# Channels-on-rows loads for every second row of x, and a normalisation moved behind the matmuls, in the first stage of a two-layer metaformer

## The chip, the cores and the metric

One Trainium2 chip, all 8 cores, one program. The video is split so that each core holds 4 of a clip's 8 frames as its own (OWN = 4) and reads all 8 for the mixing over time. The metric is the device time in microseconds of the slowest core; the kernel before takes 644.85 us (median of 3 runs, 644.45 to 645.11).

## The reference, cut to what matters

```
x = x + conv(ln_c(x))          # layer 0: focal modulation, below
x = x + ffn(ln_t(x))           # fp8/fp16-rounded two-layer MLP, 96 -> 384 -> 96
x = x + gate(ln_c(x))          # layer 1: 5x5 depthwise gate
x = x + ffn(ln_t(x))

# conv, with z = (x - mean) / sqrt(var + eps) over the 96 channels
xt  = z @ w_ft + b_ft          # 8 frames of a position: context 96 + 3 gates
ctx = gelu(conv over time 3), gelu(conv over time 5), gelu(mean over time); sum of ctx * gate
mod_t = that @ w_ht + b_ht
q, ctx, gates = split(z @ w_f + b_f)       # 96 + 96 + 3
ctx = gelu(3x3), gelu(5x5), gelu(mean over the frame); sum of ctx * gate
mod = that @ w_h + b_h
out = (q * mod * mod_t) @ w_proj + b_proj
```

x has 32 frames of 56 x 56 positions and 96 channels, float32.

## The kernel before

Five stages follow each other. A: normalise x and make q, the spatial context and the context over time. B: the depthwise convolutions, channel pair by channel pair (48 pairs), as matmuls with band matrices. C: products and projection, with the first MLP interleaved. G: the 5x5 gate. Last: the second MLP and the stores. Each engine runs its own list in order; semaphores join them. A list is written as `turns(count, lead, tail, turn)`: `turn(k, a)` names the steps of turn k, and `a(step, n)` leaves a step out where row n does not exist.

The change is in stage A, with its seams to B and C. Stage A runs over R = 28 rows; one row is 112 positions (on the partitions) x 8 frames x 96 channels. For row n:

- SyncE loads x[n] into one of 8 buffers `a_x` (`load_x`, L372) and stores q (`store_q`, L376). It also loads the weights, the time taps `tmix` (L448) and, from row 22, the first three pairs of band matrices (L396).
- VectorE takes `bn_stats` of the 8 frames (L297, four instructions), ScalarE the square root of the variance (`sd_a`, L306), VectorE its reciprocal (L311), and GpSimd multiplies the row by it in place (`scale_a`, L319). The mean is taken off by the weights, which are centred once (`centre_weights`).
- TensorE transposes the 8 frames of the scaled row, 4 and 4 (`tr_a`, L535). ScalarE copies the own frames to `a_xT` (L788) and both halves to `a_xB` (L795). A row of ones under the channels brings in the biases.
- TensorE makes the spatial context (`s_ctx`, L551, 4 frames, 99 columns), q (`q`, L542) and the context over time (`t_ctx`, L560, 7 blocks of 128 position-frames, in groups of 4 and 3 that use two PSUM banks). Each float32 matmul stands as two instructions in the trace, a transpose as one.
- VectorE copies the contexts out (`s_out`, L991, to `spat`; `t_out`, L997, to `temp`), ScalarE copies q out (`q_out`, L802).

TensorE's order in a turn is tr_a(k, first half), s_ctx(k-1), tr_a(k, second half), q(k-1), t_ctx(k-1). A run of matmuls on the identity (`keep_warm`, L512) stands ahead of stage A and between A and B. Stage B begins with `pack_gates` on VectorE (L1036 to L1039), which copies the gates out of `spat` and `temp`, with `cut_edges` on GpSimd (L334), and with s1(0) on TensorE (L597), which needs the stagings of ScalarE (L821, L826).

## Time and profile before

| | |
|---|---|
| median of 3 runs | 644.85 us |
| profiled execution, its own time | 643.42 us |
| its span, slowest core (core 1) | 641.5 us |
| spans of the 8 cores | 637.5 to 641.5 us |
| TensorE matmul busy | 584.0 us (91%) |
| VectorE busy | 539.9 us (84%) |
| ScalarE busy | 455.4 us (71%) |
| GpSimd busy | 335.5 us (52%) |

Busy shares are means over five stages with different limits. The profiled execution's time is its span and 1.9 us around it; it lies 1.4 us under the median. Rows of the timeline give the start, the duration, the engine (SPq is SyncE's queue), the line of the kernel, output and input, the count of merged instructions and, in brackets, the idle time before and what ended it.

### The profile page before, as it was taken

How to read it: one execution, taken by the hardware profiler on the slowest of the kernel's cores; microseconds unless marked ns; L12 is line 12 of the kernel's file. 1: busy time of each engine (PE TensorE's matmuls, PEld its weight loads, DVE VectorE, ACT ScalarE, POOL GpSimd, SP SyncE). 2: the span in 40 equal slices, each digit the busy share in tenths (PEclk: the TensorE clock that was granted, in tenths of full speed). 3: DMA queues.
4: the chain of work that ended last, by engine and by line, in shares of the span. 5: the costliest groups of instructions: out<-in, count | busy, mean ns of one | idle time of the engine just before them, and what ended most of it. 6: DMA issues, size and time to landing. Idle time of an engine off the chain costs nothing. (4 is left out here: it accounts for less than half of the span.)

```text
span 641.5 us, 14941 instructions; the slowest of 8 cores (637.5 to 641.5 us)
## 1 busy us (share of the span) xinstructions
PE 584.0 (91%) x5048; PEld 501.1 (78%) x5048; DVE 539.9 (84%) x1435; ACT 455.4 (71%) x906; POOL 335.5 (52%) x411
## 2 busy tenths in 40 slices
PE   5999999999999999999999999999879996777775
PEld 4888888898888888888878878778669995344453
DVE  4767776469999999999978999999965667999997
ACT  3666566688888888888638888878842322798896
POOL 5333334145565555555524788788874763032235
PEclk9999999999999999999999999999959998576555
DMA  8655637337756466544028422222006992012223
GB/s 221 179 155 168 187 99 202 120 90 183 182 161 161 128 161 160 130 128 122 2 65 225 120 71 72 70 69 73 20 1 172 259 234 59 2 45 55 55 55 98
DMA packets 37065, 76.32 MB, mean 119 GB/s; under 512 B 16474, under 2 KB 25114, under 8 KB 36798
## 3 DMA queue, kind: packets, MB, share of 16 engines
q1 hardware_dynamic: 36990, 75.36, 43.9%
q8 instruction: 42, 0.69, 0.5%
q14 instruction: 33, 0.27, 0.2%
HBM read 65.71 MB, written 15.23 MB: 126 GB/s over the span
## 5 line engine op out<-in xcount | busy, mean ns | idle before, releaser
L1301 POOL TENSOR_TENSOR spat<-spat,f_y 112x384 f32<-112x384 f32 (+1 forms) x58 | 59.8, 1032 | 91.7 <-DVE f_y L1148 91.7
L1245 POOL TENSOR_TENSOR p1t<-g1t,tgate 64x392 f32<-64x392 f32 x48 | 48.6, 1013 | 78.4 <-DVE acct L1073 72.6
L688 PEld LDWEIGHTS ps<-w2q,f_h 128*128 128x128 fp8e5 x672 | 43.1, 116 | 51.1 <-issue 32.1
L319 POOL TENSOR_TENSOR a_x<-a_x,st_rstd 112x768 f32<-112x768 f32 x28 | 41.1, 1469 | 64.6 <-DVE st_rstd L311 64.5
L688 PE MATMUL ps<-w2q,f_h 128*128 128x96 fp8e5 x672 | 50.1, 240 | 22.0 <-ACT f_y L912 18.9
L306 ACT ACTIVATE st_rstd<-stats,cols 112x4 f32<-112x4 f32 (+2 forms) x115 | 34.5, 300 | 43.1 <-DVE stats L297 42.6
L614 PE MATMUL ps<-g1s,b_w 112*112 112x108 f32 (+1 forms) x576 | 64.4, 261 | 0.3 <-DVE spat L1062 0.3
L614 PEld LDWEIGHTS ps<-g1s,b_w 112*112 112x112 f32 x576 | 63.6, 178 | 0.6 <-issue 0.6
L898 ACT ACTIVATE f_h<-ps 128x1344 f16<-128x1344 f32 (+1 forms) x49 | 60.9, 1243 | 0.1
L679 PE MATMUL ps<-f_xT,w1q 96*128 96x448 fp8e5 (+1 forms) x174 | 55.1, 438 | 4.2 <-ACT f_h L898 2.0
L614 PE MATMUL ps<-g_x,g_w 112*112 112x108 f32 (+1 forms) x576 | 57.7, 262 | 0.2
L1124 DVE TENSOR_SCALAR f_h<-f_h,b1q 128x448 f16<-128x448 f16 (+1 forms) x147 | 57.4, 443 | 0.5 <-ACT f_h L898 0.4
L614 PEld LDWEIGHTS ps<-g_x,g_w 112*112 112x112 f32 x576 | 57.1, 178 | 0.8 <-issue 0.8
L560 PEld LDWEIGHTS ps<-w_all,a_xB 97*128 97x128 f32 x392 | 48.1, 192 | 11.3 <-issue 11.3
L297 DVE BATCH_NORM_STATS2 stats<-spat 112x6 f32<-112x192 f32 x168 | 51.6, 347 | 2.9 <-POOL spat L1301 2.7
L1079 DVE TENSOR_TENSOR second<-acct,ps 64x196 f32<-64x196 f32 x96 | 49.5, 516 | 0.7
L1255 POOL TENSOR_TENSOR p2t<-g2t,tgate 64x392 f32<-64x392 f32 x48 | 48.6, 1013 | 0.0
L950 ACT ACTIVATE ps<-ps,cols,gate_in 112x448 f32<-112x448 f32 x24 | 16.7, 697 | 44.7 <-PE ps L614 44.7
L560 PE MATMUL ps<-w_all,a_xB 97*128 97x99 f32 x392 | 47.6, 273 | 0.0
L1031 DVE TENSOR_TENSOR b_wt<-tmix,consts 128x512 f32<-128x512 f32 x48 | 33.6, 702 | 14.8 <-PE ps L606 14.7
L831 ACT ACTIVATE b_tx<-second 128x392 f32<-128x392 f32 x48 | 44.5, 926 | 0.0
L997 DVE COPY second<-ps 128x396 f32<-128x396 f32 (+1 forms) x56 | 29.1, 520 | 16.7 <-PE ps L560 13.8
(123 smaller groups left out, 1636.5 us busy)
## 6 DMA issues: line engine op xcount, KB each, us to landing
b_w<-strip_copies SPq DMA_DIRECT2D x24, 593.2 KB, 6.1
g_w<-strip_copies SPq DMA_DIRECT2D x24, 593.2 KB, 6.8
b_w<-strip_copies SPq DMA_DIRECT2D x24, 397.2 KB, 6.2
a_x<-in_x SPq DMA_DIRECT2D x28, 336.0 KB, 3.6
q_scratch<-a_q SPq DMA_DIRECT2D x28, 168.0 KB, 2.8
c_q<-q_scratch SPq DMA_DIRECT2D x28, 168.0 KB, 2.3
c_x<-in_x SPq DMA_DIRECT2D x28, 168.0 KB, 2.3
y<-spat SPq DMA_DIRECT2D x27, 168.0 KB, 2.8
```

The lines of the kernel that those rows point to most:

```text
L297: op = nc.vector.bn_stats(stats[:, s.slot + n % s.depth, i, :], src[:, 2 * i:2 * i + 2, :].rearrange("p t c -> p c t"))
L560: mm = nc.tensor.matmul(ps[:, A_T[h], CG * (b - lo):CG * (b - lo) + CG], a_xB[:, n % 2, TP * b:TP * b + TP], wft[:, :], start=True, stop=True)
L614: mm = nc.tensor.matmul(o[:, lo:hi], w[:, POS * (1 - off):POS * (2 - off)], rhs[:, lo + off * OWN:hi + off * OWN], start=(i == 0), stop=(i ...
L679: mm = nc.tensor.matmul(ps[:, f_bank(l, n) + m, 0:POS * frames(n)], w1q[l][:, 128 * m:128 * m + 128], f_xT[:, n % DEPTH, 0:POS * frames(n) ...
L688: mm = nc.tensor.matmul(ps[:, F_Y, C * j:C * j + C], f_h8[:, n % 2, HALF * m + POS * j:HALF * m + POS * j + 128], w2q[l][:, m, :], start=( ...
L831: nc.scalar.activation(b_tx[:, p % 2], t_block_cols(p, TP), ACT.Copy).then_inc(b_tx_in, 1)
L898: nc.scalar.activation(h16_slot(l, n), ps[:, f_bank(l, n):f_bank(l, n) + HB, 0:POS * frames(n)], ACT.Copy).then_inc(sF[l].h16, 1)
L1079: op = nc.vector.tensor_tensor(temp[0:OWNP, :, 2 * p + g], acct[0:OWNP, p % 2, g], ps[OWNP * g:OWNP * g + OWNP, B_TM[p % 3], 0:NT], ALU.add)
L1124: op = nc.vector.tensor_scalar(h16_slot(l, n)[:, m, :], h16_slot(l, n)[:, m, :], b1q[l][:, m:m + 1], 0.0, ALU.add, ALU.max)
L1245: nc.gpsimd.tensor_tensor(p1t[0:OWNP, p % 2], g1t[0:OWNP, p % 2], both(tgate[0:OWNP, 0]), ALU.mult).then_inc(b_p1t, 1)
L1255: nc.gpsimd.tensor_tensor(p2t[0:OWNP, p % 2], g2t[0:OWNP, p % 2], both(tgate[0:OWNP, 1]), ALU.mult).then_inc(b_p2t, 1)
L1301: nc.gpsimd.tensor_tensor(x_unit(n), x_unit(n), f_y[:, n % DEPTH, 0:frames(n)], ALU.add).then_inc(sF[l].out, 1)
```

## The change

x is given a second time as `x_cols`, channels on the partitions (96 x 112 x 8). Odd rows load it by DMA (`load_xc`) into one of 4 buffers `a_xc`, laid out channel, position, frame; even rows are transposed as before, but unscaled, and ScalarE copies them into the same buffer (`xc_a`). `t_ctx` reads `a_xc` directly, so rows of `temp` are ordered position, then frame. GpSimd copies the own frames to `a_xT` (`xT_a`) in place of its scaling.

The division by the deviation moves behind the matmuls. ScalarE computes the deviations three rows ahead and sends them by a DMA from its own queue (`sd_row`) into the row under the channels, where the ones stood, so that biases are scaled by them. ScalarE copies the spatial context out with the reciprocal as scale (`s_out`, now four instructions of 99 columns per row); VectorE multiplies the context over time while copying (`t_out`), by the reciprocal (`rstd_t`) of a 100th column. q keeps its factor, and `spat` gets a column with the reciprocal, which stands in stage C where ones stood. `s_ctx` moves 112 columns and `t_ctx` 128, where both moved 99.

At the seam to B, two matmuls with a selection matrix `own_rows` (392 and 196 columns) pick the time gates, VectorE copies them, and GpSimd multiplies the spatial gates by the reciprocal. x has 6 buffers in place of 8; the first loads of x wait in turn for the first deviations; `tmix` comes in two loads and a `lanes` table beside it; the bands of the first three pairs are loaded one kernel at a time in turns 14 to 21.

```diff
-    spat = place("spat", [POS, SLABS + OWN, CG], F32)
+    spat = place("spat", [POS, SLABS + OWN, CG + 1], F32)
...
-    XBUF = 8
+    XBUF, CBUF, QBUF = 6, 4, 2
     a_x = place("a_x", [POS, XBUF, T, C], F32)
+    a_xc = place("a_xc", [C + 1, CBUF, POS, T], F32)
+    a_q = place("a_q", [C, QBUF, HALF], F32)
     a_xT = place("a_xT", [C + 1, 2, HALF], F32)
-    a_xB = place("a_xB", [C + 1, 2, TT * TP], F32)
...
-        BANDS_FROM = 22
+        BANDS_FROM = 14
...
-                if 2 * (n - XBUF) + 2 > 0:
-                    sp.wait_ge(a_tr, 2 * (n - XBUF) + 2)
+                if n - XBUF + 1 > 0:
+                    sp.wait_ge(nA.stats, n - XBUF + 1)
+                    sp.wait_ge(a_tr, 2 * ((n - XBUF) // 2 + 1))
                 sp.dma_start(a_slot(n), x[n]).then_inc(a_x_in[n % XBUF], 16)
+
+            def load_xc(n):
+                if n % 2 == 0:
+                    return
+                if n - CBUF + 1 > 0:
+                    sp.wait_ge(a_xT_ready, n - CBUF + 1)
+                    sp.wait_ge(a_t_mm, 2 * (n - CBUF + 1))
+                sp.dma_start(a_xc[0:C, n % CBUF], x_cols[n]).then_inc(a_xc_in[n % CBUF], 16)
...
+            load_xc(1)
+
+            sp.wait_ge(a_xc_in[0], 16)
             load_x(2)
             load_x(3)
+
+            sp.wait_ge(a_xc_in[1], 32)
+            load_xc(3)
+            load_x(4)
+
+            sp.wait_ge(a_xc_in[2], 16)
+            load_x(5)
...
-            for n in range(4, XBUF):
-                load_x(n)
-
...
+                if k > 0:
+                    a(load_xc, k - 1 + CBUF)
...
-                if BANDS_FROM <= k < BANDS_FROM + BANDS:
-                    load_bands(k - BANDS_FROM)
+                if k in (BANDS_FROM, BANDS_FROM + 3, BANDS_FROM + 6):
+                    load_w0((k - BANDS_FROM) // 3)
+                if k in (BANDS_FROM + 1, BANDS_FROM + 4, BANDS_FROM + 7):
+                    load_w1((k - BANDS_FROM) // 3)
...
+            def tr_a(n, h):
+                if n % 2:
+                    return
+                pe.wait_ge(a_x_in[n % XBUF], 16 * (n // XBUF) + 16)
+                if n > 0:
+                    pe.wait_ge(a_xc_ready, n - 1 + h)
+                for j in range(OWN):
+                    mm = nc.tensor.transpose(ps[0:C, A_TR[h], POS * j:POS * j + POS], a_slot(n)[:, OWN * h + j, :], ident[0:POS, 0:POS])
+                mm.then_inc(a_tr, 1)
+
+            tr_a(0, 0)
+            tr_a(0, 1)
+            keep_warm(A_T[0], WARM_A)
...
-            def tr_a(n, h):
-                if h == 0:
-                    pe.wait_ge(nA.normed, n + 1)
-                    if n > 0:
-                        pe.wait_ge(a_xT_ready, n)
-                if 2 * n + h - 1 > 0:
-                    pe.wait_ge(a_xB_ready, 2 * n + h - 1)
-                for j in range(OWN):
-                    mm = nc.tensor.transpose(ps[0:C, A_TR[h], POS * j:POS * j + POS], a_slot(n)[:, OWN * h + j, :], ident[0:POS, 0:POS])
-                mm.then_inc(a_tr, 1)
...
-                    mm = nc.tensor.matmul(ps[0:POS, A_S, CG * j:CG * j + CG], a_xT[:, n % 2, POS * j:POS * j + POS], wf[:, C:2 * C + 3], start=True, stop=True)
+                    mm = nc.tensor.matmul(ps[0:POS, A_S, POS * j:POS * j + POS], a_xT[:, n % 2, POS * j:POS * j + POS], w_all[0:C + 1, C:C + POS], start=True, stop=True)
...
-                    mm = nc.tensor.matmul(ps[:, A_T[h], CG * (b - lo):CG * (b - lo) + CG], a_xB[:, n % 2, TP * b:TP * b + TP], wft[:, :], start=True, stop=True)
+                    mm = nc.tensor.matmul(ps[:, A_T[h], TP * (b - lo):TP * (b - lo + 1)],
+                                          a_xc[:, n % CBUF, TPOS * b:TPOS * b + TPOS, :].rearrange("c j t -> c (j t)"), w_all[0:C + 1, WIDTHS[1]:WIDTHS[1] + TP], start=True, stop=True)
...
-                a(tr_a, k, 0)
-                a(s_ctx, k - 1)
-                a(tr_a, k, 1)
-                a(q, k - 1)
-                a(t_ctx, k - 1, 0)
-                a(t_ctx, k - 1, 1)
-                if k in (3, 6):
-                    ffn_weights(k // 3 - 1)
-            turns(R, 0, 1, turn)
+                if k >= 0:
+                    a(tr_a, k + 1, 0)
+                a(s_ctx, k)
+                a(q, k)
+                if k >= 0:
+                    a(tr_a, k + 1, 1)
+                a(t_ctx, k, 0)
+                a(t_ctx, k, 1)
...
+            nc.tensor.matmul(ps[:, B_GATES[0], 0:2 * NT], own_rows[:], temp[:, :, C:C + 2].rearrange("p k g -> p g k"), start=True, stop=True)
+            nc.tensor.matmul(ps[:, B_GATES[1], 0:NT], own_rows[:], temp[:, :, C + 2], start=True, stop=True).then_inc(b_gates_mm, 1)
...
+            def xc_a(n, h):
...
+                act.wait_ge(a_tr, n + h + 1)
+                if h == 0 and n - CBUF + 1 > 0:
+                    act.wait_ge(a_xT_ready, n - CBUF + 1)
+                    act.wait_ge(a_t_mm, 2 * (n - CBUF + 1))
+                nc.scalar.activation(a_xc[0:C, n % CBUF, :, OWN * h:OWN * h + OWN].rearrange("c p t -> c t p"),
+                                     ps[0:C, A_TR[h], 0:HALF].rearrange("c (t p) -> c t p", t=OWN), ACT.Copy).then_inc(a_xc_ready, 1)
+
+            def sd_row(n):
+
+                act.wait_ge(nA.sd, n + 1)
+                if n - CBUF + 1 > 0:
+                    act.wait_ge(a_xT_ready, n - CBUF + 1)
+                    act.wait_ge(a_t_mm, 2 * (n - CBUF + 1))
+                act.dma_start(a_xc[C:C + 1, n % CBUF], st_rstd[:, n % nA.depth, :]).then_inc(a_xc_in[n % CBUF], 16)
...
+            def s_out(n):
+                act.wait_ge(a_s_mm, n + 1)
+                act.wait_ge(nA.rstd, n + 1)
+                for j in range(OWN):
+                    op = nc.scalar.activation(spat[:, OWN * n + j, 0:CG], ps[0:POS, A_S, POS * j:POS * j + CG], ACT.Copy, scale=spat[:, OWN * n + j, CG:CG + 1])
...
+                if k >= 0:
+                    a(xc_a, k + 1, 0)
+                if k <= 0:
+                    a(s_out, k)
+                a(sd_a, k + 3)
+                if k > 0:
+                    a(s_out, k)
+                a(sd_row, k + 3)
+                if k == -3:
+                    xc_a(0, 0)
+                    xc_a(0, 1)
+                a(q_out, k)
+                if k >= 0:
+                    a(xc_a, k + 1, 1)
...
             def rstd_a(n):
-                norm_rstd(dve, nA, n, T)
...
-                dve.wait_ge(a_s_mm, n + 1)
-                nc.vector.tensor_copy(spat[:, OWN * n:OWN * n + OWN, :],
...
+                dve.wait_ge(nA.sd, n + 1)
+                nc.vector.reciprocal(spat[:, OWN * n:OWN * n + OWN, CG], st_rstd[:, n % nA.depth, 0:OWN]).then_inc(nA.rstd, 1)
+
+            t_bank = lambda h: ps[:, A_T[h], 0:TP * (T_PART[h][1] - T_PART[h][0])].rearrange("p (b c) -> p b c", c=TP)
+
+            def rstd_t(n, h):
+                lo, hi = T_PART[h]
+                dve.wait_ge(a_t_mm, 2 * n + h + 1)
+                nc.vector.reciprocal(a_rt[:, n % 2, lo:hi], t_bank(h)[:, :, CG]).then_inc(a_rt_made, 1)
 
             def t_out(n, h):
                 lo, hi = T_PART[h]
-                dve.wait_ge(a_t_mm, 2 * n + h + 1)
-                nc.vector.tensor_copy(temp[:, TT * n + lo:TT * n + hi, :],
-                                      ps[:, A_T[h], 0:CG * (hi - lo)].rearrange("p (b c) -> p b c", c=CG)).then_inc(a_t_out, 1)
+                dve.wait_ge(a_rt_made, 2 * n + h + 1)
+                nc.vector.tensor_tensor(temp[:, TT * n + lo:TT * n + hi, :], t_bank(h)[:, :, 0:CG],
+                                        a_rt[:, n % 2, lo:hi].unsqueeze(2).to_broadcast([TP, hi - lo, CG]), ALU.mult).then_inc(a_t_out, 1)
...
+                a(rstd_t, k - 1, 0)
+                if k > 2:
+                    a(bn_a, k + 4)
+                a(t_out, k - 1, 0)
+                a(rstd_t, k - 1, 1)
                 a(rstd_a, k + 2)
-                if k == -2:
+                a(t_out, k - 1, 1)
+                if k <= 2:
+                    a(bn_a, k + 4)
+                if k == -3:
                     centre_weights()
-                a(s_out, k - 1)
-                a(bn_a, k + 3)
-                a(t_out, k - 1, 0)
...
-                nc.vector.tensor_copy(sgate[:], slabs[:, :, C:C + 2].rearrange("p s g -> p g s")).then_inc(b_gates, 1)
-                nc.vector.tensor_copy(tgate[0:OWNP], temp[0:OWNP, :, C:C + 3].rearrange("p k g -> p g k")).then_inc(b_gates, 1)
...
-                nc.vector.tensor_copy(tgate[OWNP:2 * OWNP, 2], temp[0:OWNP, :, C + 2]).then_inc(b_gates, 1)
+                dve.wait_ge(b_gates_mm, 1)
+                nc.vector.tensor_copy(tgate[:, 0:2], ps[:, B_GATES[0], 0:2 * NT].rearrange("p (g k) -> p g k", g=2)).then_inc(b_gates, 1)
+                nc.vector.tensor_copy(tgate[:, 2], ps[:, B_GATES[1], 0:NT]).then_inc(b_gates, 1)
...
-            def scale_a(n):
-                norm_scale(pool, nA, n, a_slot(n), a_slot(n), T)
...
+            def xT_a(n):
+                pool.wait_ge(a_xc_in[n % CBUF], xc_landed(n))
+                if n % 2 == 0:
+                    pool.wait_ge(a_xc_ready, n + 1)
+                if n - 1 > 0:
+                    pool.wait_ge(a_q_mm, n - 1)
+                    pool.wait_ge(a_s_mm, n - 1)
+                nc.gpsimd.tensor_copy(a_xT[:, n % 2, :].rearrange("c (t p) -> c t p", t=OWN), a_xc[:, n % CBUF, :, 0:OWN].rearrange("c p t -> c t p")).then_inc(a_xT_ready, 1)
+
             for n in range(R):
-                scale_a(n)
+                xT_a(n)
...
+            nc.gpsimd.tensor_tensor(sgate[:], slabs[:, :, C:C + 2].rearrange("p s g -> p g s"), slabs[:, :, CG].unsqueeze(1).to_broadcast([POS, 2, NS]), ALU.mult).then_inc(b_gates, 1)
+            nc.gpsimd.tensor_tensor(slabs[:, :, C + 2], slabs[:, :, C + 2], slabs[:, :, CG], ALU.mult).then_inc(b_gates, 1)
```

`WARM_A` goes from 8 to 4 (used twice), `XBUF, CBUF, QBUF = 6, 4, 2`. The waits on `b_gates` go from 3 to 4 and one stands ahead of `tm`. `load_xc` acts on odd rows, `xc_a` and `tr_a` on even ones.

## Rows read from the trace of the kernel before

**Rows 1.** Window of stage A: us; PE, PEld, DVE, ACT, POOL busy; granted clock, DMA share, GB/s

```profile
0.00:121.40 121.40, 113.44 (x929) 101.90 (x929) 79.61 (x236) 68.90 (x147) 44.75 (x41) 1.00 0.60 167
```

**Rows 2.** Timeline of one row in the middle of stage A

```profile
60.77 0.55 PE L535 MATMUL ps<-consts,a_x 112*96 112x112 f32 x4
...
61.16 0.94 PE L551 MATMUL ps<-w_all,a_xT 97*112 97x99 f32 x8
...
61.93 0.55 PE L535 MATMUL ps<-consts,a_x 112*96 112x112 f32 x4
...
62.32 0.92 PE L542 MATMUL ps<-a_xT,w_all 97*96 97x448 f32 x2
...
63.07 1.70 PE L560 MATMUL ps<-w_all,a_xB 97*128 97x99 f32 x14
...
64.14 1.14 DVE L997 COPY second<-ps 128x396 f32<-128x396 f32 x2 [0.37 <-PE ps L560]
...
64.61 0.55 PE L535 MATMUL ps<-consts,a_x 112*96 112x112 f32 x4
```

**Rows 3.** Timeline of the start

```profile
7.19 1.30 PE L506 MATMUL ps<-w_all,p_centre 96*96 96x195 f32 x4 [7.19 <-DMA w_all<-in_weights]
...
8.92 1.15 DVE L297 BATCH_NORM_STATS2 stats<-a_x 112x6 f32<-112x192 f32 x4
...
13.93 0.94 PE L551 MATMUL ps<-w_all,a_xT 97*112 97x99 f32 x8
...
15.84 1.70 PE L560 MATMUL ps<-w_all,a_xB 97*128 97x99 f32 x14
```

**Rows 4.** Timeline of the seam between A and B

```profile
121.39 3.76 PE L512 MATMUL ps<-consts 128*128 128x128 f32 x32
...
124.99 0.36 PE L597 MATMUL ps<-b_su,b_w 112*112 112x112 f32 x2
...
125.98 0.36 ACT L839 ACTIVATE g1s<-ps 112x224 f32<-112x224 f32 x1 [0.96 <-PE ps L598]
```

**Rows 5.** Groups by form, whole span: xcount | busy us, mean ns | idle before

```profile
L1062 DVE TENSOR_TENSOR spat<-p1s,ps 112x224 f32<-112x224 f32 x48 | 27.4, 572 | 1.6
...
L1165 DVE TENSOR_TENSOR spat<-ps,c_x 112x384 f32<-112x384 f32 x28 | 15.4, 549 | 5.2 <-PE ps L730 4.3
...
L311 DVE RECIPROCAL st_rstd<-st_rstd 112x4 f32<-112x4 f32 x81 | 11.2, 158 | 0.2 <-ACT st_rstd L306 0.2
L334 POOL TENSOR_TENSOR b_w<-b_w,consts 112x80 f32<-112x80 f32 x24 | 9.9, 414 | 8.0 <-DMA b_w<-strip_copies 7.7
...
L1222 POOL MEMSET a_xT<- 1x448 f32 x2 | 0.9, 466 | 0.1
```

**Rows 6.** Timeline of ScalarE in stage C

```profile
450.19 0.54 ACT L931 ACTIVATE c_tT<-ps 96x448 f32<-96x448 f32 x1 [0.17 <-PE ps L706]
450.63 0.29 ACT L306 ACTIVATE st_rstd<-stats,cols 112x4 f32<-112x4 f32 x1
450.82 0.53 ACT L890 ACTIVATE f_xT<-ps 96x448 fp8e5<-96x448 f32 x1
```

**Rows 7.** Windows with loads of x and q alone, and with band loads

```profile
32.00:36.00 4.00, 4.00 (x36) 3.60 (x35) 2.95 (x10) 2.51 (x6) 1.47 (x1) 1.00 0.55 161
104.00:108.00 4.00, 4.00 (x37) 3.60 (x36) 2.78 (x8) 2.50 (x7) 1.63 (x2) 1.00 1.02 281
```

**Rows 8.** DMA issues of the page: KB each, median us to landing

```profile
b_w<-strip_copies SPq DMA_DIRECT2D x24, 593.2 KB, 6.1
...
a_x<-in_x SPq DMA_DIRECT2D x28, 336.0 KB, 3.6
```

**Rows 9.** DMA issues in 20.4:20.9

```profile
q_scratch<-a_q SPq DMA_DIRECT2D x1, 168.0 KB, 3.5
gate_in<-in_f SPq DMA_DIRECT2D x1, 1.0 KB, 3.3
```

**Rows 10.** DMA issue at 106.0, between band loads

```profile
q_scratch<-a_q SPq DMA_DIRECT2D x1, 168.0 KB, 6.1
```

More of the change, by code:

```diff
@@ L474, in _ @@
                 load_bands(q)
-            for u in range(2):
-                sp.wait_ge(a_q_stored[u], 16 * (R // 2))
+            q_all_stored(sp)
             for n in range(2):
@@ L814, in _ @@
+            turns(R, 3, 0, turn)
             nc.scalar.activation(table_warm[:, 1:2], ones[:], ACT.Gelu)
```

173 lines of the change are left out of this document (86 added, 87 removed).

## The prediction

> **What bounds the kernel now.** I read the page first, then the windows by stage, then the timeline of one row, and then the start, the seam to B and the DMA views. In stage A matmuls fill 113.4 of 121.4 us at a granted clock of 1.00, while VectorE is busy 79.6, ScalarE 68.9 and GpSimd 44.8 us, and the DMA engines 60% [rows 1]. In one row TensorE goes from item to item without a gap [rows 2]: transposes 60.77 to 61.16 (0.39 us), s_ctx to 61.93 (0.77), transposes to 62.32 (0.39), q to 63.07 (0.75), t_ctx to 64.61 (1.54). That is 3.84 us a row, and TensorE's order alone sets it. So what leaves TensorE's list shortens stage A, if nothing else is late; stage B starts on TensorE right after the warm-up matmuls [rows 4] and moves along with it.
>
> **The change part by part.**
>
> *Transposes.* Odd rows lose 2 x 0.39 = 0.78 us; an odd row then costs 3.06. The wider moving operands cost nothing: t_ctx runs at 1.54/14 = 0.110 us an instruction with 99 columns, and the warm-up matmuls, with 128 weights and 128 columns, at (124.99 - 121.39)/32 = 0.113 [rows 2, 4]; at worst 14 x 0.003 = 0.04 us a row, about 1 us in all, which I leave to the range.
>
> *VectorE's loop.* From turn 3 on, t_ctx(k,0) waits for t_out(k-1,0), which stands behind bn_stats of row k+4. From the start of t_ctx's first group to VectorE's first instruction on it pass 64.14 - 63.07 = 1.07 us [rows 2]; then rstd_t 0.16, bn_stats 1.15, t_out as a product with a PSUM operand 0.55 [rows 3, 5], and about 0.05 to wake TensorE (estimate): 2.98 us, against 3.06 in a turn without transposes. It fits by 0.1 us; if it is 0.2 longer, the 11 short turns after row 5 lose about 1 us.
>
> *ScalarE.* For two rows: two roots 0.2 each (start to start 0.19 with pointer operands, [rows 6]), eight s_out at 0.19 + 95 columns x 0.83 ns = 0.27 (the slope of the 448-column copy: 0.44 start to start, [rows 6]), two q copies 0.44, two DMA issues at most 0.3, two xc_a. These write single numbers 32 bytes apart: at least 0.44 us like the copy in runs of 16, at most 448 x 572/224 = 1.14 us, by VectorE's strided product [rows 5]. The sum is 4.3 to 6.3 us against TensorE's 3.84 + 3.06 = 6.90. It hides.
>
> *GpSimd.* xT_a copies 448 numbers a lane: at least 0.47 us (a memset of 448) and at most 448 x 414/80 = 2.3 us (the short runs of cut_edges) [rows 5]; I take 0.9, nearer to the memset, since both move one long list. For an even row it follows transposes (0.39 + 0.3), xc_a (0.54 to 1.14): 2.2 to 4.1 us after the turn began, and s_ctx wants it after 3.84. It hides except at both upper ends together.
>
> *Feeding.* Per row x 0.344 MB, q 0.172 MB and, every second row, 0.344 MB of columns: 0.688 MB in 3.45 us, 199 GB/s. Before, x and q took 0.55 of the engines at 161 GB/s, and band loads filled them at 281 [rows 7]; so the share is about 0.7. In turns 14 to 21 the bands (3 x 1.01 MB) add 0.38 MB a turn: 1.07 MB, 3.80 us at 281 GB/s where TensorE wants 3.45. That is a backlog of 8 x 0.35 = 2.8 us against some 7 to 9 us between issue and need of an x load, of which 3.6 us is the landing and 2.2 a band in front [rows 8]. q's store has less room: it took 6.1 us between band loads [rows 10] and must be back within two rows, about 6. I take +1.5 us for this stretch, bounds 0 and +4.5.
>
> *Start.* s_ctx(0) began at 13.93. Now the raw row can be transposed on landing, and s_ctx(0) waits for the centred weights, whose copies stand behind bn_stats of row 1 (8.92 + 1.15) and take some 0.6: about 11. With nothing late t_ctx(5) would start at 11 + 1.53 + 5 x 3.06 + 3 x 0.78 = 30.2, against 15.84 + 5 x 3.84 = 35.0 before [rows 2, 3]: -4.9 us. But SyncE holds x(2), x(3) until the deviations of row 0 have landed, the columns of row 3 and x(4) until those of row 1, x(5), the MLP weights (0.79 MB) and all behind them until those of row 2. Deviations of row 1 leave at 10.07 + 0.6 and land 3.3 us later, like the small load of rows 9: 14.0. x(4), second in line, lands at 14.3 + 0.688 MB/281 + 2.4 (3.6 less its own 1.2 of transfer, [rows 8]) = 19.1, and bn_stats of row 4 stands ahead of t_out(0,0): t_ctx(1,0) at 21.0, before 19.7. Row 2's deviations land at about 18.9 (x(2) at 13.8, bn_stats, 0.6, 3.3), x(7) then at 18.9 + 1.82 MB/281 + 2.4 = 27.8, and bn_stats of row 7 stands ahead of t_out(2,0): t_ctx(3,0) at 29.7, before 27.4. Then the pace is TensorE's: t_ctx(5) at 36.6, +1.5 us. I take +0.5, near the end that the landings give.
>
> *After row 5.* 22 turns: before 21 x 3.84 + 3.06, now 10 x 3.84 + 12 x 3.06: -11 x 0.78 = -8.6 us.
>
> *Seam to B.* TensorE gets two gate matmuls behind the 32 warm-up instructions and ahead of s1(0): 2 x (392 + 196) columns at 0.75 us/896 [rows 2] = 1.0 us, at most 2 if reading every 99th number halves the rate. ScalarE waits 0.96 us there for s1(0) already [rows 4], so nothing hides it: +1.0. GpSimd's two gate products come ahead of the first cut_edges, at most 336 x 5.2 ns = 1.7 us [rows 5], and lie under the 3.6 us of warm-up. VectorE's gate copies run while it waits for t2(0). B, C, G and the last stage keep their instructions, but for one more row in the transposes of C: nothing.
>
> **Sum.** -8.6 + 0.5 + 1.5 + 1.0 = -5.6 us. The profiled execution's 643.42 (span 641.5 and 1.9 around it) becomes 637.8; it lies 1.4 under the median, so from 644.85 the forecast is 639.2 us.
>
> **The rivals.**
>
> *Nothing is late.* The start gains its 4.9 and the bands hide: -8.6 - 4.9 + 1.0 = -12.5, 632.3 us. For it: DMA at 60% [rows 1]. Against it: three loads in a row that wait for a landing each.
>
> *The feed is late throughout.* +1.5 at the start, +4.5 with the bands, 2 at the seam: -0.6, 644.2 us. The place is VectorE's queue, where bn_stats of a row four ahead stands in front of t_out; a late x then stops TensorE within half a turn. For it: the 281 GB/s that full engines move against the 309 wanted [rows 7]. Against it: only 8 turns want that. GpSimd and xc_a both at their upper ends would cost 0.3 us an even row and come out near it.
>
> *Slower: the deviation rows choke the DMA engines.* Each row adds 112 packets of 32 bytes into one partition, 7 an engine. If one costs as much as a packet of x (3 KB; 1.22 us for 7), stage A needs 25.3 MB/281 = 90 us and 28 x 1.22 = 34: 124, with 2 for the first landing and 1 for the seam 127, against 121.4: about +6, 651 us. It decides from 0.145 us a packet, where 90 + 28 x 7 x 0.145 + 3 = 121.4. Against it: 128 packets of 8 bytes landed in 3.3 us beside a q store's 3.5 [rows 9], though into 128 partitions. The Trainium skill speaks for it: "DMA: Bandwidth & Descriptors" (Specifications) asks for at least 512 bytes, below which the engine reads, modifies and writes. By that rule these packets are the bad kind; no row here shows writes of this size into one partition, so the rival keeps its chance.
>
> **How the numbers follow.** The forecast holds 0.47, by itself 636 to 642.5. Nothing late 0.20; late feed 0.20, of which half is still faster and most of the rest within the bound; the choked engines 0.10; something slower that I don't name 0.03. What a measurement can tell from no change is 0.2%, 1.3 us. So faster 0.77, within 0.10, slower 0.13. The range runs from 633, which leaves out the lower part of the first rival, to 646.5, which takes in the late feed and leaves out the choke.
>
> **What would show it.** TensorE's rows in the middle should alternate 3.84 and 3.06 us, with eight transpose instructions every second row and t_ctx still at 0.110 each. The last t_ctx should end near 115, where it ended at 121.4, and s1(0) should start 4.6 us behind it, with the gate matmuls between. At the start t_ctx(1) and t_ctx(3) should wait for VectorE, and VectorE for x. The DMA share should be about 0.7 in rows 6 to 13 and full in turns 14 to 21. The forecast is wrong if short turns are longer than 3.2 us (the VectorE loop or the feed), if ScalarE or GpSimd shows no idle time, or if DMA shares are near 1 already in rows 6 to 13 (the packets). If the span falls by less than stage A does, a later stage gave it back, for which nothing here speaks.

## The result: slower, and where stage A lost it

The changed kernel took 649.17 us (median of 20 runs, 646.91 to 652.73) against 645.58 of the kernel before beside it: ratio 1.006, 95% interval 1.0042 to 1.0078. On a second chip the ratio was 1.0069 (1.0042 to 1.0095). Ratios leave out executions in which the cores of a die ran longer at a lower granted clock. The forecast was 639.2 us with a range of 633 to 646.5. The profiled execution took 647.26 us, its slowest core 645.3 (before 641.5).

Some lines of the profile's page of core 5 of the changed kernel: the span, two lines of the 40 slices (16 us each), two DMA queues (q1 is SyncE's, q10 ScalarE's, which carries the deviation rows alone) and GpSimd's new group.

```profile
span 643.7 us, 14838 instructions; the slowest of 8 cores (638.4 to 645.3 us)
...
PEclk9699999999999999999999999999969998575575
DMA  4899997237755455444028422222007991021223
...
q1 hardware_dynamic: 38606, 80.36, 46.6%
...
q10 hardware_dynamic: 3584, 0.10, 0.4%
...
L1292 POOL COPY a_xT<-a_xc 97x448 f32<-97x448 f32 x28 | 27.8, 996 | 85.5 <-DMA a_xc<-st_rstd 43.5
```

The second slice of the clock line, 16 to 32 us, stands at 6: TensorE lost its clock at the start, which it had not before. The DMA line is low in the first slice and at 9 from 32 to 96 us.

**The pace is the one forecast.** Timeline of core 7 in the middle of stage A, an even and an odd row [rows 2]:

```profile
53.24 0.55 PE L552 MATMUL ps<-consts,a_x 112*96 112x112 f32 x4
...
53.63 0.95 PE L586 MATMUL ps<-w_all,a_xT 97*112 97x112 f32 x8
...
54.41 0.92 PE L578 MATMUL ps<-a_xT,w_all 97*96 97x448 f32 x2
...
55.16 0.55 PE L552 MATMUL ps<-consts,a_x 112*96 112x112 f32 x4
...
55.55 1.74 PE L596 MATMUL ps<-w_all,a_xc 97*128 97x128 f32 x14
...
56.76 1.14 DVE L307 BATCH_NORM_STATS2 stats<-a_x 112x6 f32<-112x192 f32 x4
...
57.13 0.95 PE L586 MATMUL ps<-w_all,a_xT 97*112 97x112 f32 x8
...
57.82 0.55 DVE L1060 TENSOR_TENSOR second<-ps,a_rt 128x396 f32<-128x396 f32 x1
...
57.91 0.92 PE L578 MATMUL ps<-a_xT,w_all 97*96 97x448 f32 x2
...
58.66 1.72 PE L596 MATMUL ps<-w_all,a_xc 97*128 97x128 f32 x14
```

From t_ctx to t_ctx 58.66 - 55.55 = 3.11 us without transposes; rows with them take 3.87. VectorE's t_out begins 57.82 - 55.55 = 2.27 us after t_ctx did and ends at 2.82: it fits.

**The start lost 4.4 us.** Windows of core 7 (us, busy time of PE, PEld, DVE, ACT, POOL, granted clock, DMA share, GB/s), and below them its timeline:

```profile
8.00:16.00 8.00, 6.86 (x43) 6.15 (x42) 4.02 (x17) 2.37 (x6) 2.00 (x2) 1.00 0.37 95
16.00:24.00 8.00, 5.66 (x24) 4.13 (x25) 2.40 (x9) 4.80 (x13) 1.91 (x2) 0.63 0.52 126
24.00:32.00 8.00, 7.07 (x42) 6.01 (x41) 4.38 (x17) 1.76 (x6) 0.00 (x0) 0.73 0.99 295
48.00:72.00 24.00, 24.00 (x199) 21.40 (x198) 15.96 (x69) 16.62 (x48) 7.32 (x8) 1.00 0.84 229
72.00:104.00 32.00, 30.41 (x232) 25.28 (x231) 19.68 (x76) 20.25 (x60) 7.95 (x8) 1.00 0.99 270
```

```profile
16.80 1.01 PE L586 MATMUL ps<-w_all,a_xT 97*112 97x112 f32 x8 [1.94 <-ACT spat L854]
...
19.99 1.15 DVE L307 BATCH_NORM_STATS2 stats<-a_x 112x6 f32<-112x192 f32 x4 [4.18 <-DMA a_x<-in_x]
...
21.55 1.60 SPq L386 DMA_DIRECT2D a_x<-in_x  x2
...
21.88 3.35 PE L596 MATMUL ps<-w_all,a_xc 97*128 97x128 f32 x14 [1.32 <-DVE second L1060]
...
23.20 0.60 SPq L398 DMA_DIRECT2D q_scratch<-a_q  x1
...
31.26 1.15 DVE L307 BATCH_NORM_STATS2 stats<-a_x 112x6 f32<-112x192 f32 x4 [0.21 <-DMA a_x<-in_x]
...
31.60 0.54 ACT L848 ACTIVATE a_q<-ps 96x448 f32<-96x448 f32 x1 [3.78 <-DMA q_scratch<-a_q]
...
32.19 0.99 PE L578 MATMUL ps<-a_xT,w_all 97*96 97x448 f32 x2 [1.12 <-ACT a_q L848]
...
32.33 0.55 DVE L1060 TENSOR_TENSOR second<-ps,a_rt 128x396 f32<-128x396 f32 x1
...
33.41 1.74 PE L596 MATMUL ps<-w_all,a_xc 97*128 97x128 f32 x14
```

From 8 to 24 us, when the kernel needs its first rows, the DMA engines work at 37 and 52%, because SyncE stands at its holds; from 24 us on they are full. x(4) comes at 19.99, so t_ctx(1) waits for t_out behind its bn_stats until 21.88. TensorE, idle before that, runs it at the lower of its two levels, 1.2 GHz: 3.35 us where the middle takes 1.72. Then two things are late together. x(7), issued behind the last hold, the MLP weights and x(6), lets its bn_stats begin only at 31.26, and t_out(2,0) stands behind these until 32.33, so t_ctx(3) could not have begun before 32.9. And q's copy of row 2 waits 3.78 us for the store of row 0, which SyncE could issue only at 23.20 and which was back 8.4 us later; with it t_ctx(3) begins at 33.41. By the mean of the cores t_out(2,0) ends at 31.2 and t_ctx(3) begins at 31.9: x(7) holds the row up for longer than the store does.

**Band loads cost 2.2 us.** Waits of core 1 from 72 to 101 us (total, times, longest):

```profile
POOL a_xT L1292 <- DMA a_xc<-st_rstd: 18.7, 6, 6.0
ACT a_q L848 <- DMA q_scratch<-a_q: 8.4, 5, 4.0
...
DVE stats L307 <- DMA a_x<-in_x: 3.0, 2, 2.4
```

Its longest stop of TensorE there, before s_ctx of row 21:

```profile
87.08 0.52 ACTq L842 DMA_DIRECT2D a_xc<-st_rstd  x1
...
97.39 0.98 POOL L1292 COPY a_xT<-a_xc 97x448 f32<-97x448 f32 x1 [5.99 <-DMA a_xc<-st_rstd]
...
98.43 1.04 PE L586 MATMUL ps<-w_all,a_xT 97*112 97x112 f32 x8 [2.18 <-POOL a_xT L1292]
98.65 0.54 ACT L848 ACTIVATE a_q<-ps 96x448 f32<-96x448 f32 x1 [4.02 <-DMA q_scratch<-a_q]
```

What TensorE waits for is GpSimd's copy, and that waits for the deviation row, which landed 10.3 us after its issue; the store of q was back at nearly the same time. On all eight cores the deviation row of row 21 landed 8.4 to 10.3 us after its issue, when the row's columns had been there for 2.6 to 4.8 us. Of the 13 stops of TensorE over 0.25 us between 60 and 112 us, 12 ended with a deviation row and one, on core 5, with a store of q.

**The seam cost 2.2 us more than before.** Core 7, last t_ctx to s1(0) [rows 4]:

```profile
120.54 1.72 PE L596 MATMUL ps<-w_all,a_xc 97*128 97x128 f32 x14
122.10 3.73 PE L543 MATMUL ps<-consts 128*128 128x128 f32 x32
125.67 1.59 PE L615 MATMUL ps<-second,consts 128*128 128x392 f32 x2
127.08 0.90 PE L616 MATMUL ps<-second,consts 128*128 128x196 f32 x2
127.80 0.38 PE L638 MATMUL ps<-b_su,b_w 112*112 112x112 f32 x2
```

**The account.** The table holds means over eight cores, in us, from each core's timeline: t_ctx(0) and t_ctx(5) begin; t_ctx(5) to (13), (13) to (22), (22) to (27); t_ctx(27) to s1(0); s1(0) begins; the lengths of B, C, G and the last stage; the mean span and the slowest core's. Kernels other than the first two are the experiments below.

| | t(0) | t(5) | 5-13 | 13-22 | 22-27 | seam | s1(0) | B | C | G | last | mean | slowest |
|---|---|---|---|---|---|---|---|---|---|---|---|---|---|
| before | 15.4 | 35.2 | 31.3 | 34.5 | 18.4 | 5.1 | 124.6 | 192.6 | 155.7 | 64.4 | 102.7 | 639.9 | 641.5 |
| changed | 12.6 | 39.6 | 28.5 | 33.2 | 17.1 | 7.3 | 125.6 | 192.3 | 156.2 | 64.7 | 103.2 | 642.1 | 645.3 |
| before_again | 15.3 | 35.1 | 31.3 | 34.5 | 18.4 | 5.1 | 124.5 | 192.5 | 156.5 | 64.8 | 102.5 | 640.8 | 642.5 |
| after_again | 12.4 | 40.4 | 28.5 | 32.8 | 17.1 | 7.3 | 126.0 | 192.3 | 157.8 | 65.2 | 103.0 | 644.3 | 651.9 |
| no_holds | 19.8 | 39.6 | 28.5 | 33.1 | 17.1 | 7.3 | 125.5 | 192.3 | 157.0 | 65.1 | 102.9 | 642.8 | 646.5 |
| fillers | 12.5 | 40.6 | 28.6 | 33.5 | 17.1 | 7.3 | 127.0 | 192.3 | 157.3 | 65.0 | 102.9 | 644.6 | 650.1 |
| late_ffn | 12.3 | 37.8 | 30.0 | 33.2 | 17.1 | 7.3 | 125.3 | 192.3 | 157.9 | 65.0 | 103.2 | 643.7 | 649.1 |
| one_hold | 12.7 | 36.4 | 29.9 | 33.4 | 17.1 | 7.3 | 124.0 | 192.3 | 156.8 | 65.2 | 103.2 | 641.5 | 645.7 |
| bands_late | 12.6 | 40.2 | 28.5 | 31.0 | 19.5 | 7.8 | 127.0 | 192.3 | 157.4 | 65.1 | 103.0 | 644.8 | 650.2 |
| q_three | 12.4 | 39.2 | 28.5 | 32.4 | 17.2 | 7.3 | 124.6 | 192.1 | 157.7 | 64.2 | 103.0 | 641.6 | 644.0 |
| spread | 12.4 | 39.9 | 28.9 | 31.9 | 17.1 | 7.3 | 125.0 | 192.3 | 157.7 | 65.3 | 103.0 | 643.4 | 646.8 |
| short_warm | 12.3 | 39.8 | 28.5 | 33.1 | 17.1 | 5.0 | 123.5 | 192.3 | 157.3 | 65.5 | 102.8 | 641.5 | 646.3 |
| combo | 12.4 | 36.8 | 29.5 | 31.3 | 17.1 | 5.0 | 119.7 | 192.1 | 157.7 | 66.1 | 102.9 | 638.6 | 642.8 |
| combo_two | 12.3 | 35.8 | 29.4 | 33.0 | 17.1 | 5.2 | 120.5 | 192.4 | 157.2 | 64.7 | 102.4 | 637.1 | 640.8 |
| pitch_99 | 12.4 | 40.0 | 28.5 | 32.6 | 17.1 | 7.3 | 125.4 | 192.5 | 157.4 | 64.6 | 102.6 | 642.6 | 645.6 |

The best case of each stretch gives the pace: 28.5 + 31.0 + 17.1 = 76.6 us from row 5 to row 27, where the kernel before takes 84.2, so -7.6. Against it stand +4.4 at the start, +2.2 with the bands (33.2 - 31.0) and +2.2 at the seam: s1(0) is 1.0 us late by the mean of the cores. B, C, G and the last stage add 1.1. The rest of the 3.8 us of the spans is unevenness: the slowest core lay 1.6 us above the mean and now lies 3.2 above it, since each core loses another amount at the start and with the bands: s1(0) begins at 123.8 to 125.7 us before and at 122.1 to 128.1 now.

### The profile page after: what moved, and what is told of

It is laid out like the page before. It is cut to its first block and busy times, and to the rows that moved or that the text cites. A ratio compares the mean times of both kernels' runs of the same rounds, so it can differ in the third digit from the quotient of the medians.

```text
span 643.7 us, 14838 instructions; the slowest of 8 cores (638.4 to 645.3 us)
## 1 busy us (share of the span) xinstructions
PE 581.7 (90%) x4940; PEld 494.1 (77%) x4940; DVE 524.6 (82%) x1462; ACT 459.4 (71%) x962; POOL 318.4 (49%) x408
## 3 DMA queue, kind: packets, MB, share of 16 engines
q10 hardware_dynamic: 3584, 0.10, 0.4%
## 5 line engine op out<-in xcount | busy, mean ns | idle before, releaser
L1365 POOL TENSOR_TENSOR spat<-spat,f_y 112x384 f32<-112x384 f32 (+1 forms) x58 | 61.2, 1056 | 92.0 <-DVE f_y L1214 92.0
L1292 POOL COPY a_xT<-a_xc 97x448 f32<-97x448 f32 x28 | 27.8, 996 | 85.5 <-DMA a_xc<-st_rstd 43.5
L655 PE MATMUL ps<-g1s,b_w 112*112 112x108 f32 (+1 forms) x576 | 64.4, 261 | 0.3 <-DVE spat L1128 0.3
L1190 DVE TENSOR_SCALAR f_h<-f_h,b1q 128x448 f16<-128x448 f16 (+1 forms) x147 | 54.9, 426 | 0.9 <-ACT f_h L960 0.7
L596 PEld LDWEIGHTS ps<-w_all,a_xc 97*128 97x128 f32 x392 | 48.8, 198 | 7.4 <-issue 5.9
L596 PE MATMUL ps<-w_all,a_xc 97*128 97x128 f32 x392 | 50.3, 281 | 0.5 <-DVE second L1060 0.5
L1098 DVE TENSOR_TENSOR b_wt<-tmix,lane_rows 128x512 f32<-128x512 f32 x48 | 33.7, 705 | 15.7 <-PE ps L647 15.5
L307 DVE BATCH_NORM_STATS2 stats<-a_x 112x6 f32<-112x192 f32 x112 | 31.9, 347 | 14.9 <-DMA a_x<-in_x 14.9
```

The lines of the kernel that those rows point to most:

```text
L307: op = nc.vector.bn_stats(stats[:, s.slot + n % s.depth, i, :], src[:, 2 * i:2 * i + 2, :].rearrange("p t c -> p c t"))
L596: mm = nc.tensor.matmul(ps[:, A_T[h], TP * (b - lo):TP * (b - lo + 1)], a_xc[:, n % CBUF, TPOS * b:TPOS * b + TPOS, :].rearrange("c j t -> ...
L655: mm = nc.tensor.matmul(o[:, lo:hi], w[:, POS * (1 - off):POS * (2 - off)], rhs[:, lo + off * OWN:hi + off * OWN], start=(i == 0), stop=(i ...
L1190: op = nc.vector.tensor_scalar(h16_slot(l, n)[:, m, :], h16_slot(l, n)[:, m, :], b1q[l][:, m:m + 1], 0.0, ALU.add, ALU.max)
L1365: nc.gpsimd.tensor_tensor(x_unit(n), x_unit(n), f_y[:, n % DEPTH, 0:frames(n)], ALU.add).then_inc(sF[l].out, 1)
```

## The experiments

Each is an edit of the changed kernel, unless it says otherwise, and its ratio is to the kernel before on the same chip.

### The start

**no_holds.** SyncE's three waits for deviation rows go.

```diff
-            sp.wait_ge(a_xc_in[0], 16)
             load_x(2)
             load_x(3)
-            sp.wait_ge(a_xc_in[1], 32)
             load_xc(3)
             load_x(4)
-            sp.wait_ge(a_xc_in[2], 16)
             load_x(5)
```

> The changed kernel, in which SyncE no longer waits for deviation rows 0, 1 and 2 to land before it issues x(2), the columns of row 3 and x(5). Theory 1 (these holds leave the DMA engines idle early, so x, the q stores and all behind them come late): t_ctx of row 5, which began at 37.1 to 41.0 us by core (mean 39.5) and at 35.1 in the kernel before, begins at 31 to 35, and the time against the kernel before falls from 1.006 to 0.993 to 0.999. Rival (the loads only move ahead of the deviation rows, which then land later behind them, and the waits change their name): t_ctx of row 5 stays at 38 or later and the ratio at 1.004 or more.

Ratio 1.0042 (1.0021 to 1.0062). t(5) stays at 39.6: the rival's number, but by another course. Core 0, DMA issues from 4 to 20 us (KB each, median us to landing) and GpSimd's first copy:

```profile
a_x<-in_x SPq DMA_DIRECT2D x5, 336.0 KB, 11.6
...
a_xc<-st_rstd ACTq DMA_DIRECT2D x4, 3.5 KB, 8.4
```

```profile
6.20 0.59 ACTq L839 DMA_DIRECT2D a_xc<-st_rstd  x1
...
15.38 0.98 POOL L1289 COPY a_xT<-a_xc 97x448 f32<-97x448 f32 x1 [14.48 <-DMA a_xc<-st_rstd]
```

A row of 3.5 KB, issued at 6.20, is waited for until 15.38, though it has a queue of its own: none of its packets moves before 12.3, while SyncE's loads go through the same engines. So t(0) begins at 19.8, but from t(1) on no row stops. The holds do what they are there for; they trade one late landing for several.

**fillers.** Dummy matmuls keep TensorE going in the gaps.

```diff
+                if k == 1:
+                    keep_warm(A_W[0], 8)
                 a(s_ctx, k)
+                if k == 1:
+                    keep_warm(A_W[0], 1)
+                if k == 3:
+                    keep_warm(A_W[0], 5)
                 a(q, k)
...
+                if k == 1:
+                    keep_warm(A_W[0], 6)
                 a(t_ctx, k, 0)
```

> The changed kernel with dummy matmuls (128 x 128, some 0.23 us each at the full clock) on TensorE where it waits at the start: 8 ahead of s_ctx(1), 1 ahead of q(1), 6 ahead of t_ctx(1), 5 ahead of q(3). The holds stay. Theory 1 (what the start loses is the wait for loads; the clock's fall between 17 and 26 us adds some 3 to 4 us on the slower cores): granted clock near 1.00 there, t_ctx(1) 1.7 us long and not 3.35, t_ctx of row 5 earlier by 1 to 4 us, ratio 1.000 to 1.004. Rival (the loads alone set the start, and a faster row only waits longer for the next one): t_ctx of row 5 and the ratio as they were.

Ratio 1.0033 (1.0012 to 1.0055), t(5) 40.6. The fillers do their work and it brings nothing, as the rival has it. Core 0:

```profile
21.63 1.83 PE L596 MATMUL ps<-w_all,a_xc 97*128 97x128 f32 x14 [1.03 <-DVE second L1068]
...
30.97 0.99 PE L578 MATMUL ps<-a_xT,w_all 97*96 97x448 f32 x2 [1.47 <-ACT a_q L856]
```

t_ctx(1) takes 1.83 us, and row 2 begins at 24.9 by the mean of the cores, 1.8 earlier; but q(3) waits for the copy that waits 4.5 us for the store of row 0, and row 3 begins at 32.4 as against 31.9. x(7) comes no earlier either: its bn_stats begin at 30.0 by the mean of the cores, 29.6 without the fillers.

**one_hold** keeps the first hold alone and loads the MLP weights in turns 3 and 4.

```diff
-            sp.wait_ge(a_xc_in[1], 32)
-            sp.wait_ge(a_xc_in[2], 16)
-            for l in range(2):
-                sp.dma_start(p_ffn[:, l], ffn_weights_in[l][:, 0:FFN_COLS]).then_inc(s_load_f, 16)
...
+                if k in (3, 4):
+                    sp.dma_start(p_ffn[:, k - 3], ffn_weights_in[k - 3][:, 0:FFN_COLS]).then_inc(s_load_f, 16)
...
-                if k in (4, 7):
-                    ffn_weights((k - 1) // 3 - 1)
+                if k in (7, 10):
+                    ffn_weights((k - 1) // 3 - 2)
```

> The changed kernel with only the first of SyncE's three holds (the one for deviation row 0), and with the MLP weights loaded in turns 3 and 4 and transposed in turns 7 and 10. With no hold at all the first t_ctx began at 19 to 20 us and not at 12.5, since deviation row 0 took 8.8 us to land behind 2.6 MB, but no later row stopped; t_ctx of row 5 began at 39.6 as with the holds. Theory 1 (what sets the start is how much lies ahead of each deviation row in the DMA engines; 0.8 MB of weights and the holds are what can go): t_ctx(0) at 12.5, t_ctx of row 5 at 32 to 36, ratio 0.998 to 1.002. Rival (the 4.5 MB of x and columns alone set the start): t_ctx of row 5 at 38 or later, ratio 1.004 or more.

Ratio 1.0021 (1.0000 to 1.0042): t(0) 12.7 and t(5) 36.4, just outside the 32 to 36 of theory 1. 0.6 of the 3.2 us is the weights' transposes, which now come after row 5. **late_ffn** is the same with all holds kept.

> The changed kernel with all three holds, but with the MLP weights loaded in turns 3 and 4 and transposed in turns 7 and 10. With this and without the second and third hold t_ctx of row 5 began at 36.4 us by the mean of the cores, with the weights early and no hold at 39.6, in the changed kernel at 39.6 (0.6 of it is the weights' transposes ahead of row 5). Theory 1 (0.8 MB of weights ahead of x(6) and the q stores is what the start loses most by): 36 to 37. Rival (the second and third hold are, and the weights only stand in the time that they leave): 38 to 39.

Ratio 1.0025 (1.0003 to 1.0047), t(5) 37.8, between the two: without the 0.6 us, moving the weights gives 1.2 to 2.0 us (from 39.6 or 40.4), dropping two holds a further 1.3. With the weights out of its way x(7) lands at 25.7 by the mean of the cores, where it was 29.5.

### The band loads

**bands_late** loads them as the kernel before did, both bands of a quad in turns 22, 23 and 24.

```diff
-        BANDS_FROM = 14
+        BANDS_FROM = 22
...
+                if BANDS_FROM <= k < BANDS_FROM + BANDS:
+                    load_bands(k - BANDS_FROM)
```

> The changed kernel with the first band loads in turns 22, 23 and 24, both bands of a quad together as in the kernel before, and not spread from turn 14. Theory 1 (the band loads make x and the q stores late in turns 14 to 21): the long turns there (20 to 21 took 4.4 to 6.7 us by core where 3.11 is the pace) go, the mean over cores gains 2 to 3 us before row 22, the cores spread less, ratio 1.000 to 1.003. Rival (what is moved collides with the same loads some turns later, or comes too late for s1(0)): as much is lost in turns 23 to 28 or at the seam, ratio 1.004 to 1.008.

Ratio 1.0079 (1.0050 to 1.0109). Rows 13 to 22 take 31.0 us, the full 2.2 gained; rows 22 to 27 take 19.5 in place of 17.1 and the seam 0.5 more. The rival: the loss moves with the loads. (The pace of the turn from row 20 to 21, in which row 22 is transposed, is 3.87 us and not the 3.11 of the expectation.)

**q_three** gives q a third buffer (two small tensors of stage B move to make room).

```diff
-    XBUF, CBUF, QBUF = 6, 4, 2
+    XBUF, CBUF, QBUF = 6, 4, 3
```

> The changed kernel with three buffers for q and not two (two small tensors of stage B move behind its other buffers to make room). In the changed kernel q_out waits 2 to 4 us for a q store in turns 17 to 21, behind band loads, and once at row 2 or 3 behind the MLP weights. Theory 1 (the full DMA engines stop TensorE by the q store's return, two rows after it): turn 20 to 21 falls from 4.4 to 6.7 us towards 3.1, the mean over cores of the time between row 5 and the last row falls by 2 to 3 us, row 2 to 3 by 1 us; ratio 1.000 to 1.003. Rival (x is late in the same places, because the engines can't carry all of it): the wait moves from q_out to bn_stats or to the deviation row, and the turns stay as long; ratio 1.004 to 1.007.

Ratio 1.0036 (1.0016 to 1.0057). Waits of core 4 from 66 to 101 us, the first lines:

```profile
POOL a_xT L1292 <- DMA a_xc<-st_rstd: 13.6, 5, 4.3
DVE a_rt L1055 <- PE ps L596: 10.5, 9, 1.6
```

No line of ScalarE waiting for a store is left; rows 13 to 22 gain 0.4 to 0.8 us (32.4 against 33.2 and 32.8), not 2 to 3. Mostly the rival, though the wait did not have to move: the deviation rows came first before too, and every stop of TensorE over 0.25 us between 60 and 112 us, nine over the cores, now ends with one. At the start the store was worth as little: t_ctx(3) begins at 31.6 in place of 31.9, as x(7) lands no earlier (29.4).

**spread** draws the same six loads out over turns 11 to 23 (and the copies that they read by one turn).

```diff
-        BANDS_FROM = 14
+        BANDS_FROM = 11
...
-                if k in (BANDS_FROM, BANDS_FROM + 3, BANDS_FROM + 6):
-                    load_w0((k - BANDS_FROM) // 3)
+                if k in (BANDS_FROM, BANDS_FROM + 5, BANDS_FROM + 10):
+                    load_w0((k - BANDS_FROM) // 5)
```

> The changed kernel with the same six band loads in turns 11, 13, 16, 18, 21 and 23, 12 turns and not 7. Theory 1 (it is the rate that is wanted in turns 14 to 21, 1.07 MB a turn, that exceeds what the engines move): at 0.9 MB a turn the stalls go, 2 to 3 us less between row 5 and the last row by the mean over cores, ratio 1.000 to 1.003. Rival (each band, 1 MB in one piece, holds up the q store and the deviation row behind it whatever the mean rate): single turns still lose 0.5 to 2 us at each of the six loads, ratio 1.004 to 1.007.

Ratio 1.0028 (1.0003 to 1.0053). Rows 13 to 22 take 31.9, 5 to 13 take 28.9: 0.5 to 0.9 us gained in both together. Single turns still lose up to 1.2 us, so each load by itself also holds something up.

### The seam

**short_warm** has 6 warm-up matmuls there, not 16.

```diff
-        WARM_A, WARM_B, WARM_TAIL, WARM_MEANS, WARM_ROWS, WARM_TR, WARM_G = 4, 16, 4, 6, 4, 5, 20
+        WARM_A, WARM_B, WARM_TAIL, WARM_MEANS, WARM_ROWS, WARM_TR, WARM_G = 4, 6, 4, 6, 4, 5, 20
```

> The changed kernel with 6 warm-up matmuls (12 instructions) ahead of the two gate matmuls at the seam, and not 16 (32 instructions, 3.6 us). Theory 1 (only TensorE's own list stands ahead of s1(0), so the gate matmuls' 2.1 us can take the place of warm-up): last t_ctx to s1(0) 5.0 us and not 7.3, ratio 1.002 to 1.004. Rival (s1(0) waits for staging on other engines, or stage B begins at half clock): the same 7 us, or B longer by what the seam gains, ratio 1.005 or more.

Ratio 0.9994 (0.9972 to 1.0016), below what theory 1 gave. Core 0:

```profile
115.44 1.72 PE L596 MATMUL ps<-w_all,a_xc 97*128 97x128 f32 x14
...
118.34 1.59 PE L615 MATMUL ps<-second,consts 128*128 128x392 f32 x2
...
120.47 0.39 PE L638 MATMUL ps<-b_su,b_w 112*112 112x112 f32 x2
```

5.03 us from t_ctx to s1(0), and B stays at 192.3: the gate matmuls are warm-up enough. The seam explains 2.3 us; the ratio fell by 4 us, and what the other 2 are, its profile (C 157.3, slowest core 646.3) does not show.

### Together

**combo** joins one_hold (weights in turns 2 and 3), q_three, spread and short_warm.

> The changed kernel with four edits together: one hold and the MLP weights in turns 2 and 3, three buffers for q, the band loads spread over turns 11 to 23, 6 warm-up matmuls at the seam and not 16. If what the start, the bands and the seam lost is one mechanism each and they don't share a cause, the gains add up: start 3 to 5 us, bands 2 to 3, seam 2.2, and the spread of the cores goes down; ratio 0.985 to 0.990. If stage C gives part of it back (it took 157.2 us by the mean of the cores in four variants and 156.2 in the changed kernel, 155.7 before), 0.990 to 0.995.

Ratio 0.9951 (0.9930 to 0.9973): the one complete variant that beats the kernel before. The gains add up in stage A: row 5 at 36.8, rows 13 to 22 at 31.3 (0.3 above the pace), seam 5.0, s1(0) 119.7, 5.9 us ahead of the changed kernel and 4.8 ahead of the kernel before. C and G are 2.0 and 1.7 us longer than in the first profile of the kernel before (1.2 and 1.3 longer than in the second) and take most of that back.

**combo_two** adds the fillers of turn 1 and the frame pitch of pitch_99 (below, with what that leaves out).

> The four edits of the first combination, the pitch of 99, and dummy matmuls where TensorE waits in turn 1 (8 ahead of s_ctx(1), 1 ahead of q(1), 6 ahead of t_ctx(1)). The first combination began s1(0) at 119.7 us by the mean of the cores, 4.8 earlier than the kernel before, but its C was 157.7 and its G 66.1. Theory (C's loss is the pitch, and the clock's fall costs the start 1.6 us or more once loads are not what it waits for): t_ctx(1) at full clock, s1(0) at 117 to 118.5, C 156, ratio 0.988 to 0.992. Rival (what an earlier stage gains is lost in C and G whatever the pitch; a faster row at the start waits for the next load): ratio 0.994 to 0.997.

Ratio 0.9940 (0.9914 to 0.9967). Now that neither x(7) (landed at 21.8 by the mean) nor a store stops row 3, the fillers gain 1.0 us at row 5 (the pitch changed with them), and the cores lie at 35.3 to 36.2 there (combo 35.3 to 39.3). Rows 13 to 22 lose 1.7 again (33.0): every core loses 0.6 to 2.2 us in one turn between rows 14 and 16, beside smaller losses. C stays at 157.2. So neither theory holds whole.

### The later stages

**pitch_99** keeps the reciprocal deviations in a tensor of their own, so that a frame of `spat` is 99 numbers (396 bytes) again. It leaves out one thing: the bias of the spatial modulation is multiplied by one and not by the reciprocal deviation.

```diff
-    spat = place("spat", [POS, SLABS + OWN, CG + 1], F32)
+    spat = place("spat", [POS, SLABS + OWN, CG], F32)
+    s_rt = place("s_rt", [POS, SLABS], F32)
```

> The changed kernel with the reciprocal deviations in a tensor of their own, so that a frame of the row store is 99 numbers again and not 100, and the row of ones in stage C is set as in the kernel before. In C the changed kernel's VectorE took 348 ns for a bn_stats and 620 to 655 for the MLP bias add, the kernel before 343 and 576 to 621, and VectorE is busy 99% there. Theory (the pitch of 400 bytes slows VectorE's and GpSimd's reads in C, and C follows): 343 or 344 ns, C 155.5 to 156 by the mean of the cores, ratio lower by 0.001 to 0.003 than 1.006. Rival (the other edits shift which instructions of the two engines lie beside each other, the pitch does nothing): C 156.5 to 157.7, ratio as it was.

Ratio 1.0020 (0.9994 to 1.0046). bn_stats is back at 342 to 343 ns, the bias add at 597 to 620, B at 192.5 and the last stage at 102.6; C is not (157.4). **before_100** does the reverse, in the kernel before.

> The kernel before with 100 numbers to a frame of the row store and not 99, and nothing else. Theory (the pitch costs stage C what the changed kernel lost there): bn_stats 348 ns in C, MLP bias add over 620, C 157 to 157.7 by the mean of the cores against 155.7 and 156.5, ratio 1.001 to 1.003. Rival (the pitch slows single instructions, but C's length is set by which of the two paces its rows fall into): 348 ns and C at 155.5 to 156.5, ratio 0.999 to 1.001.

Ratio 1.0017 (0.9986 to 1.0048), which can't tell the two apart by itself. Groups of VectorE in C on core 1 (365 to 435 us), first of before_100 and then of before_again:

```profile
L297 DVE BATCH_NORM_STATS2 stats<-spat 112x6 f32<-112x192 f32 x56 | 17.3, 348 | 0.0
L1148 DVE TENSOR_TENSOR f_y<-f_y,b2q 112x384 f16<-112x384 f16 x14 | 8.7, 622 | 0.0
```

```profile
L297 DVE BATCH_NORM_STATS2 stats<-spat 112x6 f32<-112x192 f32 x56 | 17.0, 343 | 0.0
L1148 DVE TENSOR_TENSOR f_y<-f_y,b2q 112x384 f16<-112x384 f16 x15 | 8.7, 583 | 0.0
```

With 100 numbers B takes 192.3, the last stage 103.0 and C 158.8 (seven cores; core 6 began 13 us late, and its C took 155.6), against 192.5, 102.5 to 102.7 and 155.7 to 156.5. So the pitch is shown, by both kernels, to cost the last stage 0.3 to 0.6 us and to save B 0.25. For C the two tests disagree: in the kernel before it takes 2.3 to 3.1 us more (1.9 to 2.7 with core 6); taking it out of the changed kernel doesn't bring C back.

**before_again** and **after_again** are the two kernels unchanged, for the stages and the ratio on later chips.

> The kernel before once more, for its stages on the chip on which the variants ran. In the first profile stage C took 155.7 us and stage G 64.4 by the mean of the cores; the variants here took 156.8 to 157.7 and 64.2 to 66.1. If the chip makes the difference, this run shows C near 157 and G near 65; if the change does, C is near 155.7 and G near 64.4 again.

> The changed kernel once more, beside the variants below. Its ratio was 1.006 on the first chip; the variants without the spread bands, with three q buffers, without holds gave 1.003 to 1.004 on others. If those edits won something, this run gives 1.005 or more again; if the chip made the difference, 1.002 to 1.004, and then only stage times can tell what each edit won. Row 5 is expected at 39 to 40.5 us, rows 13 to 22 at 33 us, s1(0) at 125 to 126, C at 156 to 158 by the mean of the cores.

C was 156.5 and G 64.8 in the kernel before, so half of the gap to the variants is the run or the chip. The changed kernel's ratio of 1.0069 with s1(0) at 126.0 speaks against the chip as the reason for the lower ratios of the variants, though most of them ran on other chips; some of their intervals overlap its own, and the stage times carry what each edit won. The lengths of C by core cluster at 154.8, 155.5, 156.1, 156.7, 157.3, 158.0, 158.6 and 159.3 over the kernels, with VectorE busy 98 to 99%. What picks among them is open.

## Why the prediction was wrong, step by step

- **The cheaper turn** held: TensorE's list sets the middle, and odd rows cost 0.76 us less. 3.11 and 3.87 stand where 3.06 and 3.84 were said; 22 turns of that make -7.6 us for -8.6. The "1 us in all" for wider operands, left to the range, was real.
- **VectorE, ScalarE, GpSimd** hide as said. xT_a took 996 ns (0.9 taken), xc_a 993 (0.44 to 1.14), four s_out 1.1 together. The slope of 0.83 ns a column in s_out doesn't come out of the two rows named, which give 0.25 us for 444 columns, 0.56; that 0.27 an instruction was met is luck.
- **The start** failed by 3.9 us: +0.5 taken, +4.4 measured. Already the chain of landings gave +1.5, and no row stood behind going 1.0 below it. The chain was right up to t_ctx(1), put at 21.0 and there at 21.2 by the mean. Its next landing was mis-sized: row 2's deviations were put at 18.9 and landed at 19.5, x(7) at 27.8 and landed at 29.5, so t_ctx(3) came at 31.9 for 29.7. "Then the pace is TensorE's" left out q's stores, which SyncE issues behind the same holds; but of the 2.2 us at t_ctx(3) the store of row 0 makes 0.6, and q_three gains 0.3 there. And the clock was taken as full though the waits were forecast: 3.35 us for 1.72. By fillers the clock alone was worth nothing while x(7) and the store were late, by one_hold and late_ffn the holds and weights are worth 2.5 to 3.4, by combo_two the clock is worth 1.0 after that.
- **The bands** were mis-sized but inside their bounds, 2.2 us for 1.5, and that it came so near is luck, for the wait was another. The step weighed x and q's store against the backlog, and took the deviation rows at 3.3 us. Beside the band loads these landed 8.4 to 10.3 us after their issue, and TensorE stood for them; q's store is worth 0.4 to 0.8 of the 2.2 (q_three). The engines also had less room than said: a share of 0.83 to 0.93 by core from 48 to 72 us, where 0.7 was put on rows 6 to 13. The 199 GB/s counted x, its columns and q; with other loads and copies core 7 moved 229.
- **The seam** took the wrong end: +2.2 for +1.0. Two passes of 588 numbers, 396 bytes apart, took 2.13 us, 1.81 ns a number, where q's 896 in a row take 0.75 us, 0.84 ns [rows 2]: the half rate, which the prediction held as its upper bound. The Trainium skill's "SBUF — State Buffer" (the note on cachelines under Door 1) says that accesses which cross to a new line of 16 bytes each time pay a penalty; by it the upper end was the likelier, and the trace agrees. That ScalarE already waited there was read as proof that nothing hides the matmuls; that 3.6 us of warm-up stood ahead of them, and could shrink by as much, was not asked.
- **"B, C, G and the last stage: nothing"** failed: +1.1. One more number to a frame moved the rows of `spat`, a cost outside stage A that no step of the prediction touched; it is shown for the last stage (+0.3 to +0.6) and B (-0.25). The rest lies in C and G, where the kernel before alone differs by 1.2 us between its two profiles, and its cause stays open.
- **The slowest of eight** was never forecast: stalls that differ by core raise the slowest one by 1.6 us more than the mean.
- **The choke by small packets** didn't come. The 3584 packets (3136 of 32 bytes, and 448 of 4 that report landings) took 0.4% of 16 engines over 643.7 us, 0.010 us each, where that rival begins at 0.145. The Trainium skill's "DMA: Bandwidth & Descriptors" (Specifications) asks for at least 512 bytes for the full rate; 32 bytes in 0.010 us are indeed slow for their size, but too few to fill the engines. What the deviation rows cost is their landing, 4.2 us in the median at the start of the changed kernel, 8.4 with all loads ahead of them and 8.4 to 10.3 for row 21 beside band loads, not the 3.3 taken from [rows 9].

Of the rivals the late feed came nearest (644.2, its start +1.5, bands +4.5, seam 2), with its loss at another place: 4.4 at the start, where a late x did stop VectorE's queue, and 2.2 with the bands, where a late deviation row stopped GpSimd's.

## What to carry to other kernels

Where a step is put behind a DMA, list everything that its issuing engine sends later, stores too, and follow each up to the instruction that needs it back; a chain that ends at the loads misses the buffer that isn't free. Price every landing, a tiny one too, beside the loads that will be under way then, not at a quiet moment. Where a wait is forecast for TensorE, price the next rows at the lower clock, and don't count on mending the clock before the wait. For a kernel timed by its slowest core, a change that makes the cores uneven costs more than its mean shows (3.8 us here for 2.2); and a changed pitch is a change to every later stage that reads the tensor.

## What the runs showed of the hardware

- A tiny transfer on a queue of its own is late beside the bulk of another queue: 3.5 KB took 8.4 us in the median, while loads of 336 KB took 11.6; the first was issued at 6.20 us, moved no packet before 12.3 and was waited for until 15.38. The Trainium skill's "DMA: Bandwidth & Descriptors" (Queues, rings and completion order) has each engine take turns between queues packet by packet; by that alone such a row would pass after a few packets, and this row did not. What kept it is not shown.
- GpSimd's copy of 448 numbers 32 bytes apart took 996 ns, its memset of 448 466 [rows 5]. The Trainium skill's "GPSIMD Engine Reference" (Performance pitfalls for Q7 kernels) gives half as much again for steps over 8 bytes; the ratio here is 2.1, against a memset, which reads nothing.
- A frame pitch of 400 bytes in place of 396 raises bn_stats in C from 341 to 344 ns to 346 to 348, in both kernels.
